# Moving late weight loads behind the score-stack rows, and the mask loads to ScalarE's queue

**Profile.** One profiled execution on the slowest core, in us unless ns is written; L12 is line 12 of the kernel. 1 busy time (PEld: TensorE's weight loads), 2 busy tenths in 40 slices (PEclk: granted clock), 3 DMA queues, 4 the chain that ended last, 5 costly groups with the idle time before them and its releaser, 6 DMA issues.

```text
span 143.9 us, 1835 instructions; the slowest of 8 cores (134.4 to 143.9 us)
## 1 busy us (share of the span) xinstructions
PE 118.0 (82%) x600; PEld 79.1 (55%) x600; DVE 77.8 (54%) x187; ACT 60.5 (42%) x121; POOL 41.7 (29%) x79
## 2 busy tenths in 40 slices
PE   6917999800079906999999999999999999999992
PEld 4704877600066505847655576465767676656751
DVE  6254468900049922759786454468747564545232
ACT  4076012942000003648687685845343433334740
POOL 7834500699900000000020250250207228200250
PEclk9995569997558995599999999999999999999999
DMA  2099994676565550000000000000000000000022
GB/s 77 14 262 261 363 352 145 71 85 62 62 40 61 65 62 3 0 5 5 5 2 5 0 0 5 0 2 0 0 0 7 0 0 0 0 0 0 5 73 73
DMA packets 5523, 7.80 MB, mean 54 GB/s; under 512 B 1377, under 2 KB 4426, under 8 KB 5386
## 3 DMA queue, kind: packets, MB, share of 16 engines
q1 hardware_dynamic: 5378, 7.62, 24.8%
q10 hardware_dynamic: 136, 0.07, 0.3%
HBM read 5.07 MB, written 0.52 MB: 39 GB/s over the span
## 4 chain that ended last, share of the span: by engine, by line
PE 63%; DMA 19%; ACT 5%; DVE 4%; SPq 3%; POOL 2%; issue 2%; ACTq 0%; DVEq 0%
DMA k_stack<-front_r 9%; PE bank L1083 7%; PE bank L1000 7%; PE bank L1057 7%; PE bank L1002 6%; PE bank L1001 5%; PE bank L1094 5%; DMA q_stack<-max_T 5%; DMA tok_m<-in_qmask_tok 5%; PE bank L1006 5%; PE bank L1129 3%; PE bank L1011 3%; PE bank L1040 2%; PE bank L1113 2%; SPq L442 2%
## 5 line engine op out<-in xcount | busy, mean ns | idle before, releaser
L843 DVE TENSOR_REDUCE mx<-bank 128x2 f32<-128x512 f32 x32 | 21.2, 687 | 21.7 <-PE bank L1057 21.7
L1057 PE MATMUL bank<-k_stack,q_stack 128*128 128x256 f32 x64 | 16.6, 361 | 12.4 <-DMA k_stack<-front_r 11.8
L661 ACT ACTIVATE probs<-bank 128x512 f32<-128x512 f32 x32 | 18.4, 597 | 13.5 <-PE bank L1083 12.1
L1057 PEld LDWEIGHTS bank<-k_stack,q_stack 128*128 128x128 f32 x64 | 12.8, 234 | 18.0 <-DMA k_stack<-front_r 12.1
L1083 PE MATMUL bank<-q_stack,k_stack 128*128 128x512 f32 x32 | 15.5, 506 | 4.9 <-DMA q_stack<-max_T 4.6
L924 DVE SCALAR_TENSOR_TENSOR raw<-raw,rw 128x256 f32<-128x256 f32 x28 | 13.7, 488 | 7.9 <-ACT raw L704 7.3
L1000 PE MATMUL bank<-w_hi,q_stack 128*128 128x512 f32 (+1 forms) x40 | 16.6, 416 | 0.0
L489 POOL TENSOR_SCALAR rstd<-mv 128x1 f32<-128x1 f32 (+1 forms) x6 | 1.4, 230 | 52.0 <-DVE mv L872 51.9
L1047 PE MATMUL bank<-warm 128*128 128x256 bf16 x80 | 15.4, 333 | 1.1 <-POOL warm L493 1.1
L704 ACT ACTIVATE raw<-bank 128x512 f32<-128x512 f32 x16 | 9.5, 597 | 14.6 <-PE bank L1006 14.6
L1002 PE MATMUL bank<-w_hi,q_stack 128*128 128x512 f32 (+1 forms) x40 | 14.9, 372 | 0.0
(11 more groups left out here) (121 smaller groups left out, 189.2 us busy)
## 6 DMA issues: line engine op xcount, KB each, us to landing
raw<-in_w_experts SPq DMA_DIRECT2D x1, 2048.0 KB, 14.0
q_stack<-front_r SPq DMA_DIRECT2D x12, 128.0 KB
raw<-in_w_late SPq DMA_DIRECT2D x1, 840.0 KB, 8.1
x<-in_x_tok SPq DMA_DIRECT2D x2, 256.0 KB, 5.2
ctx_T<-in_ctx_T SPq DMA_DIRECT2D x2, 256.0 KB, 7.9
out_y<-probs SPq DMA_DIRECT2D x4, 128.0 KB, 1.7
k_stack<-front_r SPq DMA_DIRECT2D x6, 64.0 KB
raw<-in_w_q SPq DMA_DIRECT2D x1, 256.0 KB, 8.5
```

The source lines that it names most:

```text
L661: s_.activation(probs[:, kt, grp], ST_BANK[m % 2], ACT.Exp).then_inc(S["exp_ready"], 1)
L843: v.tensor_reduce(mx[:, i, 2 * c:2 * c + 2], S_BANK[n % 2].rearrange("p (r n) -> p r n", r=2), axis=AX.X, op=ALU.max).then_inc(S["max_read ...
L1057: last = t.matmul(S_BANK[n % 2][:, j * T:(j + 1) * T], q_stack[:, s, hd, q * P:(q + 1) * P], k_stack[:, s, hd // R], start=True, stop=True)
```

**Starting point.**

| | before |
|---|---|
| measured time, median of 3 runs | 140.28 us |
| lowest and highest | 140.23 and 145.94 us |
| span of the profiled execution (slowest core, core 1) | 143.9 us |
| spans of the other seven cores in it | 134.4 to 141.9 us |
| PE busy | 118.0 us (82%) |
| DVE, ACT, POOL busy | 77.8, 60.5, 41.7 us |
| SyncE's DMA queue | 5378 packets, 7.62 MB |
| chain that ended last | PE 63%, DMA 19% |

**Computes.**

```python
def xattn(query, key_value, query_mask, kv_mask, w_q, w_k, w_v, w_out):
    Q = (query @ w_q).reshape(B, Tq, 16, 16).transpose(0, 2, 1, 3)
    K = (key_value @ w_k).reshape(B, Tkv, 4, 16).transpose(0, 2, 1, 3)
    V = (key_value @ w_v).reshape(B, Tkv, 4, 16).transpose(0, 2, 1, 3)
    K, Q = rope(K), rope(Q)
    K, V = repeat(K, 4, axis=1), repeat(V, 4, axis=1)
    mask = kv_mask[:, None, None, :] & query_mask[:, None, :, None]
    scores = where(mask, einsum('bhqd,bhkd->bhqk', Q, K) / sqrt(16), finfo.min)
    out = einsum('bhqk,bhkd->bhqd', softmax(scores), V)
    return out.transpose(0, 2, 1, 3).reshape(B, Tq, 256) @ w_out

def ffn(x, ...):
    xc = silu(pointwise(causal_depthwise_conv(x)))
    x1 = x + xc
    top_v, top_i = top_k(x1 @ router_w.T + router_b, 2)
    rw = sum(one_hot(top_i) * softmax(top_v))
    ye = silu(einsum('bsd,eod->bseo', x1, expert_w) + expert_b)
    h = rmsnorm(x1 + einsum('bse,bseo->bso', rw, ye) @ out_w.T + out_b)
    return h + gelu(h @ down.T + down_b) @ up.T + up_b

x = x + xattn(layernorm(x), ctx, mask_q, mask_kv, ...)     # x, ctx: 16 x 256 x 256
x = x + ffn(layernorm(x), ...)
```

**Patch.**

`load_late` and `load_experts` are new steps of SyncE that hold the three loads formerly issued with the other inputs; their beats put them behind `q_lo_rows(1)`, the last rows of the second stack. The three loads of masks are issued by ScalarE, ahead of its table load, with the query mask by tokens first. The steps that split the late and the experts' weights get later beats, on ScalarE (`late_first`, `experts_first`) and on GpSimd (`late_rest`, `experts_rest`). The three bias rows are issued at beat 32.

```diff
-    "late_first": (32,),
-    "experts_first": (35, 37, 39, 46),
+    "late_first": (69,),
+    "experts_first": (69, 74, 78, 86),
...
-    "late_rest": (33,),
-    "experts_rest": (37, 45, 52, 56),
+    "late_rest": (75,),
+    "experts_rest": (75, 78, 80, 89),
...
-    "bias_row": (37, 37, 38),
+    "bias_row": (32, 32, 32),
+    "load_late": (53,),
+    "load_experts": (54,),
...
         @block.sync
             sp.dma_start(x[:, 0], a["x_tok"][0]).then_inc(S["x_in0"], 16)
-            sp.dma_start(key_m8.rearrange("p b t -> p (b t)"),
-                         a["key_mask"].rearrange("b t -> (b t)").partition_broadcast(P)).then_inc(S["mask_in"], 16)
-            sp.dma_start(tok_m8, a["qmask_tok"]).then_inc(S["mask_in"], 16)
-            sp.dma_start(qry_m8.rearrange("p b t -> p (b t)"),
-                         a["qry_mask"].rearrange("b t -> (b t)").unsqueeze(0)).then_inc(S["qry_in"], 16)
...
-            sp.dma_start(raw[:, EARLY:LATE], a["w_late"]).then_inc(S["w_late_in"], 16)
-            sp.dma_start(raw[0:HID, UP_AT:EXPERTS_AT], a["w_up"]).then_inc(S["w_late_in"], 16)
-            sp.dma_start(raw[:, EXPERTS_AT:], a["w_experts"]).then_inc(S["wx_in"], 16)
...
+            def load_late(_):
+                sp.dma_start(raw[:, EARLY:LATE], a["w_late"]).then_inc(S["w_late_in"], 16)
+                sp.dma_start(raw[0:HID, UP_AT:EXPERTS_AT], a["w_up"]).then_inc(S["w_late_in"], 16)
+
+            def load_experts(_):
+                sp.dma_start(raw[:, EXPERTS_AT:], a["w_experts"]).then_inc(S["wx_in"], 16)
...
                     q_lo_rows(s)
+                for c in due("load_late", beat):
+                    load_late(c)
+                for c in due("load_experts", beat):
+                    load_experts(c)
                 for n in due("bias_row", beat):
...
         @block.scalar
+            act.dma_start(tok_m8, a["qmask_tok"]).then_inc(S["mask_in"], 16)
+            act.dma_start(key_m8.rearrange("p b t -> p (b t)"),
+                          a["key_mask"].rearrange("b t -> (b t)").partition_broadcast(P)).then_inc(S["mask_in"], 16)
+            act.dma_start(qry_m8.rearrange("p b t -> p (b t)"),
+                          a["qry_mask"].rearrange("b t -> (b t)").unsqueeze(0)).then_inc(S["qry_in"], 16)
             act.preload_act_table(ACT.Exp)
```

**Outcome.** Slower: a run takes 13.5% more time than it did.

The changed kernel took 159.9 us in the median (157.9 to 160.7, 4 runs) against 141.9 us (140.2 to 145.9, 4 runs) of the kernel before: ratio 1.135, 95% interval 1.113 to 1.157. It is slower by some 18 us. Some executions of any kernel run in a slower state of the chip; the ratios here leave those out, the medians are of all runs. The span of the profiled execution is 158.9 us (slowest core, core 0).

What follows compares the result with a forecast made beforehand. The prediction took the first 62 us, where TensorE waits for transfers, as the bound the change acts on. Sum: 140.3 - 3 (masks) - 3 (rows) + 2 (given back) = 136.3 us; it predicted 136.2 us, range 132.5 to 140.0.

Steps and rivals of the forecast that it cites:

- The masks come before 6.7 us, 3 us off the front: Front, normalising of x: masks from ScalarE's queue arrive before 6.7 us instead of 8.46 us, about 3 us off.
- The rows stood behind the weights, 3 us more: First stack's rows: ready at 19 to 27 us behind the weights; without them they end at 37.5 instead of 40.4 us.
- the rows' own slow rate (64 GB/s): Row transfers after about 25 us until 54 us: they move at a mean of 64 GB/s, a limit of their own.
- The maxima's row comes 6 us earlier: Before the transposed scores: the maxima's row, landing as the second stack's rows ended, comes about 6 us earlier in all.
- delay the maxima's row on the shared DMA engines: Way to no gain or slower: weights delay this row, the 6 us are eaten, 143.5 us; slower by over 2% 0.06.
- 350 GB/s: Experts' weights, 3 MB queued behind the rows: some 9 us at this rate, landing near 58 us.
- The late casts cost 2 us: Attention: four casts of 1.04 us and one of 0.62 us between ScalarE's exponentials, plus possible weight waits; 2 us lost.

**Why the prediction was wrong.**

The prediction was 136.2 us, 4 us faster; the kernel took 159.9 us against 141.9 us. The main cause is the position of the weights: 3 MB queued just behind the rows of the second stack share the DMA engines with those rows and with the 16 KB row of maxima, which every transposed score waits for. The transposed scores began 13.5 us after that row's issue instead of 3.3 us (median core; 2.4 to 7.0 us before), and the stretch from the first scores to the first transposed scores grew from 11.1 to 21.4 us. With the loads alone put back in front it was 12.3 us and the kernel took 151.6 us, 8.3 us less. With the loads held until that row had landed, it was 13.4 us and the kernel took 156.2 us, as the weights then held up later work.

- **"The masks come before 6.7 us, 3 us off the front": nothing was gained.** The 3 us were read on core 1, the latest of the eight cores: the scale of its normalising started at 9.67 us, the median core's at 7.59 us. On ScalarE's queue the key mask landed 5.3 to 6.5 us after its issue, beside the weights and the context, instead of 3.2 to 5.7 us, and the scale started at 8.09 us; in all seven kernels profiled with the masks on ScalarE's queue it started at 8.0 to 8.4 us in the median core. With the masks moved and nothing else changed the kernel took 144.4 us against 143.1 us of the kernel before beside it, ratio 1.038 (1.019 to 1.057): no gain, and perhaps a loss, which these runs do not size. The Trainium skill, page "DMA: Bandwidth & Descriptors", section "SWDGE vs HWDGE vs iDMA", says that DMAs issued by different engines run on the same 16 DMA engines, so that a second queue saves only issue time. The traces agree: the key mask was issued at 1.18 us in both kernels and landed no earlier on the other queue.

- **"The rows stood behind the weights, 3 us more": not gained.** The last rows of the first stack landed 16.7 us after their issue both with the weights behind them and with the weights in front of them. Most rows were queued at 20 to 27 us, as the weights ended, so little was left to wait for. With the bias rows late, the weights behind gave 13.3 us against 14.1 us in front; there the first scores also began 3.0 us earlier (36.8 against 39.8 us), 2.2 us of it because the query rows were queued earlier. So a front without 3 MB of weights may be worth its 3 us, by an earlier issue and not by a shorter wait; but kernels with the same front scatter by 2.5 us there, and the changed kernel kept none of it. The prediction had the rows' own slow rate (64 GB/s) right.

- **The bias rows, which the prediction put at nothing.** The three bias rows, moved from beats 37 and 38 to 32, put 384 packets of 46 B right behind the last rows of the first stack and ahead of the key rows of the second. With them back at their old beats and the weights still late, the first stack's rows landed 13.3 us after their issue instead of 16.7 us, and the first scores began at 36.8 us instead of 41.2 us. With the weights in front the effect is smaller and the ranges overlap: from the issue of these rows to the first scores it took 13.7 us in the median of 16 cores with the bias rows late (11.7 to 16.7) and 16.0 us in that of 24 with them early (12.7 to 17.4). Why packets queued after the last rows of the first stack delay these is open.

- **"The maxima's row comes 6 us earlier": it came 13.6 us later.** The first transposed scores began at 62.4 us against 48.8 us. The prediction named this as its way to a slower kernel ("delay the maxima's row on the shared DMA engines"), but sized the whole at 143.5 us. Three things were mis-sized. The weights do not move at 350 GB/s beside the rows: a 16 KB packet took 1.45 to 1.84 us there against 0.64 to 0.77 us in the front, and the experts' load took 21.7 us to land. The small row does not slip past: its first packet started 7 us after the issue, as the rows of the second stack ended, which the weights had slowed, and its last ones went two per 16 KB packet, 0.63 us apart. And TensorE, idle meanwhile, was granted 1.2 GHz when it went on, for 5 to 7 us: from there to the end the changed kernel took 93.0 to 94.9 us, and cores that had the same late casts but kept the full clock took 91.3 us. The kernel before paid a part of this too (88.7 us in the median core, 86.9 us at the full clock).

- **"The late casts cost 2 us": they cost some 4.3 us.** From the first transposed scores to the end it took 86.9 us with early casts and 92.6 us with late ones, the loads being in front in both; on cores that kept a granted clock of 1.00 throughout it was 87.0 and 91.3 us, so 1.4 us of the 5.7 us go with the clock. The prediction counted ScalarE's 4.8 us of casts and left out GpSimd's subtractions (2.37 us each on 1024 columns), beside which VectorE's small operation on the maxima went from 0.17 to 2.30 us and a normalising from 0.41 to 2.12 us.

The 18.4 us between the median cores are 3.4 us in the front, 10.3 us at the maxima's row (the weights' position) and 4.7 us behind it, most of which is the casts. In the front the first stack's last rows were queued as early as before (24.5 against 24.6 us) and landed 3.6 us later after that, which is the bias rows' part; what the masks may have lost and the missing weights given cannot be told apart from the scatter.

**What to carry to other kernels.**

Before a bulk load is moved behind other transfers, look at what small transfer on the critical path will be issued while it runs; here a second queue did not shield it. It waited for the rows queued before it on the other queue, which the bulk load slowed, and then paid in units of the bulk load's packets. Ask first whether the rows that are to gain were waiting for the load at all: compare when they were queued with when the load ended. And read a wait on all cores before pricing it, since the page shows only the slowest one.

Weight preparation sat in idle time in the front; moved among the exponentials it cost some 4.3 us, part of it through VectorE operations that waited for whole GpSimd instructions. A wait on TensorE can cost more than its length: after the long wait for the row its clock was at the lower level.

**What the runs showed of the hardware.**

- 384 packets of 46 B, with 17 KB in all, queued after the last rows of the first stack rather than later, raised their landing from 13.3 to 16.7 us after the issue, in every core, where the 3 MB of weights came late; with the weights in front the ranges of the cores overlap.
- A 16 KB copy on ScalarE's queue (32 packets of 512 B) started 1.4 us after its issue on the 14 cores where no 1 KB packet of SyncE's queue started in between, and 2.9 to 8.7 us after it on the 36 cores where 200 or more did. Beside 16 KB packets its own packets took 5.6 to 5.9 us, otherwise 0.4 to 1.9 us.
- Rows of 1 KB from SBUF to SBUF took 149 to 217 ns each in most of the stretches with queued rows, but 47 ns when only a few were under way (16 to 20 us, changed kernel, core 0). In the slices full of such rows the changed kernel's core 0 moved 53 to 64 GB/s.
- A 16 KB packet of a weight load took 2.8 times as long beside such rows (1827 against 651 ns in the same execution).
- TensorE did nothing from 56 to 64 us on core 0 of the changed kernel, at a granted clock of 0.50, and the next 5 us of work ran at 0.50 as well. On all eight cores of that kernel the lower level held for 5.1 to 6.9 us after the wait; on the cores of the eight kernels where the transposed scores began 2.4 to 2.9 us after the row's issue there was none in the following 30 us.
